# Attention keys laid out block-diagonally over 128 rows in an eight-core convolution, attention and mixture-of-experts kernel

## The chip, the cores and the metric

The kernel runs as one program on the eight cores of one Trainium2 chip. Each core takes four of the 32 images and works alone. The metric is the device time in microseconds of the slowest core. The profile below is of one execution and of the slowest core in it, core 6, unless a row says otherwise.

## The reference

What is computed, cut to what matters here (B, C, H, W = 32, 64, 56, 56; 8 heads of 8 channels; every input is float32):

```python
x = x + conv_ref(_ln_c(x), ...)            # pooled attention, below
t = _to_tokens(x)
t = t + ffn_ref(_ln_t(t), ...)             # t + mixture of 8 experts, top 2

# conv_ref
q = adaptive_avg_pool2d(x, 16, 16)
q = q + dwconv3x3(q, qconv_w, qconv_b)
q = (layernorm(q.reshape(b, c, -1).transpose(0, 2, 1), qnorm_g, qnorm_b) @ qw.T)
q = q.reshape(b, -1, HEADS, HD).transpose(0, 2, 1, 3)      # 256 queries a head
pools = concat of the same for grids of 11, 8, 6 and 4     # 237 keys
kv = (layernorm(pools) @ kvw.T).reshape(b, -1, 2, HEADS, HD)
k, v = kv split
attn = softmax(einsum('bhqd,bhkd->bhqk', q, k) * SCALE)
o = (einsum('bhqk,bhkd->bhqd', attn, v) -> b, 256, c) @ projw.T + projb
out = jax.image.resize(o on 16 x 16, (b, c, 56, 56), 'bilinear')
```

## The kernel before, in words

A core's four images are two pairs. In the code `p` is the pair and `b` the image in it; the two images of a pair stand beside each other on the 128 partitions.

**Order of the work.** Each engine runs a list of steps written out by hand: `ORDER_PE`, `ORDER_ACT`, `ORDER_DVE`, `ORDER_POOL` and `ORDER_SP`, then a body repeated per chunk and a tail. An engine takes its steps strictly in that order, and each step waits on semaphores for what it reads. The first part pools and normalises both pairs, does attention of pair 0 and then of pair 1. The second part runs over 14 chunks of 448 pixels (`resize`, `centre2`, `rows`, `first`, `second`), the experts; its first chunks are woven into the attention of pair 1.

**Attention of one image.** Its eight heads are numbered by `j` (0 to 3) and `g` (0 or 1).
- `sel` (TensorE) puts queries and keys of a head at rows 32j to 32j+31 of a PSUM bank, one bank for each `g`. Of the 32 rows, 24 hold three copies of the eight channels as high and low parts, so that the fp32r products keep their precision, and row 24+g holds a 1 or the negated maximum.
- `qk` copies each bank, 494 columns (256 queries, 238 keys), from PSUM into the tile `qk`: ScalarE takes g = 0 (L902), VectorE g = 1 (L1095), side by side.
- `score` (TensorE, L559) is two products for each of eight `n`: 32 rows of contraction, 128 queries stationary, 238 keys moving. The two PSUM banks 4 and 5 are used in turn.
- `max` (VectorE, L1127) reduces two heads at a time; product n waits for the maximum of n-2 (`wait_score`).
- `shift` transposes the maxima on TensorE, `add` (VectorE, L1134) adds them to the queries in place.
- `exp` (TensorE, L566), again two products of 32 rows for each `n`, now the keys stationary and 256 queries moving; `prob` (ScalarE, L926) takes the exponential out of PSUM.
- `pv` (TensorE, L748) multiplies with the values, `osum` copies the sums (L933), `recip` takes Ln and Exp of the denominators (ScalarE, L788 and L791), `onorm` multiplies (GpSimd, L801), `oproj` projects (TensorE, L812).

Around this stand `conv` (nine taps of a grid as products of 128 rows, L659), `evac` (ScalarE takes the pooled grids out of PSUM), `router` (L766), `share_exp`, a step of the routing of chunk 0 that ScalarE has ahead of `osum` of pair 1, and `weigh`/`gelu` of the experts.

## Time and profile before

| | us |
|---|---|
| three runs of the kernel | 261.39, 265.31, 266.4 |
| median | 265.31 |
| the profiled execution | 263.99 |
| its span on the slowest core, first to last instruction | 262.2 |
| its spans on all eight cores | 251.5 to 262.2 |

The span leaves 1.8 us of the profiled execution's own time outside it. Each row of a timeline gives start and duration in us from the start of the span, then engine, line, operation, output and inputs, shapes and count, and in brackets the idle time ahead of it with what ended it. PE is TensorE, PEld its weight loads, DVE VectorE, ACT ScalarE, POOL GpSimd. The granted clock is TensorE's: 1.00 is its upper level (2.4 GHz), 0.50 its lower (1.2 GHz).

### The profile page before, as it was taken

To read this page: it belongs to the slowest core of one execution; us is meant where nothing else is said; L and a number is where in the kernel's file an instruction comes from. 1 tells how busy PE (TensorE), PEld (TensorE's weight loads), DVE (VectorE), ACT (ScalarE), POOL (GpSimd) and SP (SyncE) were. 2 spreads that over 40 slices of the span, in tenths; PEclk is the share of its full clock that TensorE was granted. 3 is DMA by queue.
4 is the path that set the end of the run, shared out by engine and by line. 5 is a ranking of instruction groups with operands and counts; after the bars stand their busy time and mean duration, and the time that the engine had idled before them with its cause. 6 is when DMAs were issued, how large, how long until landed. Compare 5 with 4: busy or idle time off the path is not lost.

```text
span 262.2 us, 4825 instructions; the slowest of 8 cores (251.5 to 262.2 us)
## 1 busy us (share of the span) xinstructions
PE 242.8 (93%) x1488; PEld 151.3 (58%) x1488; DVE 184.3 (70%) x460; ACT 149.7 (57%) x342; POOL 98.3 (37%) x202
## 2 busy tenths in 40 slices
PE   4789999899988998989996999999999999999995
PEld 3789998688655875634534444464554465453331
DVE  0545887781347585265892689999999999987763
ACT  0544955231396053657662567777686786775761
POOL 5831350440003003435438234744555455456010
PEclk9999999856999555559998699999999999999999
DMA  5999700000000000043987163676577558578693
GB/s 121 242 306 297 233 4 1 0 2 0 0 0 2 0 0 2 4 142 82 191 249 213 69 209 103 194 277 184 175 253 246 187 213 283 157 237 276 179 332 133
DMA packets 16832, 38.02 MB, mean 145 GB/s; under 512 B 3316, under 2 KB 8868, under 8 KB 16680
## 3 DMA queue, kind: packets, MB, share of 16 engines
q1 hardware_dynamic: 16808, 37.72, 46.9%
q8 instruction: 12, 0.20, 0.3%
q14 instruction: 12, 0.10, 0.2%
HBM read 34.07 MB, written 3.65 MB: 144 GB/s over the span
## 4 chain that ended last, share of the span: by engine, by line
PE 69%; issue 9%; DVE 5%; POOL 5%; DMA 5%; ACT 4%; SPq 1%; POOLq 0%; DVEq 0%
PE ps L1282 15%; PE ps L1301 14%; PE ps L659 5%; PE ps L559 4%; PE ps L605 4%; PE ps L630 4%; PE ps L1228 4%; PE ps L1254 3%; PE ps L566 3%; PE ps L748 3%; PE ps L812 2%; DMA prob<-rows 2%; DMA xp<-in_x 2%; PE ps L1264 2%; POOL rstd L1456 2%
## 5 line engine op out<-in xcount | busy, mean ns | idle before, releaser
L1353 ACT ACTIVATE ps<-ps,b 128x448 f32<-128x448 f32 x112 | 62.3, 603 | 30.1 <-PE ps L1282 30.1
L1282 PE MATMUL ps<-us,w 64*128 64x448 f32 x224 | 56.2, 586 | 0.4 <-DVE prob L1438 0.4
L1301 PE MATMUL ps<-prob,w 128*64 128x448 f32 x224 | 50.3, 553 | 0.0
L1438 DVE TENSOR_TENSOR prob<-ps,early 128x448 f32<-128x448 f32 x56 | 32.5, 616 | 9.7 <-ACT ps L1353 9.0
L1438 DVE TENSOR_TENSOR prob<-ps,prob 128x448 f32<-128x448 f32 x56 | 32.4, 616 | 5.5 <-ACT ps L1353 4.9
L1282 PEld LDWEIGHTS ps<-us,w 64*128 64x128 f32 x224 | 21.9, 190 | 21.6 <-issue 18.0
L926 ACT ACTIVATE prob<-ps 119x512 f32<-119x512 f32 (+1 forms) x32 | 17.5, 597 | 22.8 <-PE ps L566 22.7
L1301 PEld LDWEIGHTS ps<-prob,w 128*64 128x64 f32 x224 | 14.1, 136 | 23.6 <-issue 18.8
L605 PE MATMUL ps<-center,xp 128*112 128x128 f32 x112 | 18.8, 330 | 6.2 <-DMA center<-in_k_center 3.5
L1456 POOL TENSOR_TENSOR rstd<-varr,misc 112x8 f32<-112x8 f32 x14 | 23.1, 1650 | 1.1
L1127 DVE TENSOR_REDUCE negmax<-ps 128x2 f32<-128x474 f32 x32 | 19.9, 645 | 4.7 <-PE ps L559 4.2
L605 PEld LDWEIGHTS ps<-center,xp 128*112 128x112 f32 x112 | 17.0, 224 | 7.0 <-DMA center<-in_k_center 3.5
L1228 PEld LDWEIGHTS ps<-center,xp 64*112 64x112 f32 x224 | 16.0, 201 | 5.6 <-DVE xp L1372 3.2
L559 PE MATMUL ps<-qk 32*128 32x238 f32 x64 | 17.2, 416 | 1.9 <-DVE negmax L1127 1.5
L1464 POOL TENSOR_TENSOR xp<-xp,us 128x448 f32<-128x448 f32 x14 | 15.9, 1134 | 7.8 <-ACT us L1346 7.8
L1071 DVE TENSOR_REDUCE ssq<-sq 112x8 f32<-112x512 f32 x14 | 9.4, 681 | 11.0 <-ACT sq L837 10.9
L1453 POOL TENSOR_TENSOR varr<-ssq,misc 112x8 f32<-112x8 f32 x14 | 2.9, 204 | 37.8 <-DVE ssq L1410 37.8
L1228 PE MATMUL ps<-center,xp 64*112 64x72 f32 x224 | 16.8, 285 | 0.2 <-DVE xp L1372 0.2
L559 PEld LDWEIGHTS ps<-qk 32*128 32x128 f32 x64 | 12.0, 262 | 5.8 <-issue 4.7
L659 PE MATMUL ps<-early,convm 128*128 128x256 f32 (+1 forms) x72 | 14.7, 364 | 0.0
L630 PE MATMUL ps<-poolm,xn 112*128 112x88 f32 (+3 forms) x112 | 14.7, 284 | 0.0
L630 PEld LDWEIGHTS ps<-poolm,xn 112*128 112x128 f32 x112 | 14.2, 202 | 0.7 <-issue 0.4
(130 smaller groups left out, 389.4 us busy)
## 6 DMA issues: line engine op xcount, KB each, us to landing
early<-rows SPq DMA_DIRECT2D x28, 448.0 KB, 5.0
prob<-rows SPq DMA_DIRECT2D x28, 448.0 KB, 5.6
xp<-in_x SPq DMA_DIRECT2D x14, 224.0 KB, 6.9
out_x<-xp SPq DMA_DIRECT2D x14, 224.0 KB, 2.5
prob<-in_k_resize SPq DMA_DIRECT2D x1, 1792.0 KB, 11.1
den<-parts_rows SPq DMA_DIRECT2D x4, 128.0 KB, 4.5
rows<-exact SPq DMA_DIRECT2D x28, 14.0 KB
poolm<-in_k_pool SPq DMA_DIRECT2D x2, 147.0 KB, 6.0
```

The source lines that it names most:

```text
L559: return nc.tensor.matmul(bank(score_bank(p, b, n), 128, NKE, 256 * g), qk[r, p, b, g, 128 * qt:128 * qt + 128], qk[r, p, b, g, NQ:NTE], s ...
L605: i = pe.matmul(bank(P_TOK[n % DEEP], TILE, 128, 128 * j), xp[:, p, at:at + TILE], center[:, 0:128], start=True, stop=True)
L630: i = pe.matmul(place.rearrange("p (a r) -> p a r", a=2)[:, :, 0:length], xn[:, (CHUNKS * p + k) % DEEP, 128 * j:128 * j + 128], poolm[:, ...
L659: pe.matmul(out, convm[:, a, tap, :], src[:, dy:dy + n, dx:dx + n], start=(tap == 0), stop=False)
L926: act.activation(prob[0:n, b, u, a, :, :].rearrange("p g q -> p (g q)"), bank(exp_bank(p, b, m), n, 2 * NQ), ACT.Exp, scale=SCALE).then_in ...
L1127: dve.tensor_reduce(negmax[:, b, qt, row:row + 2], src, AX_X, ALU.max, negate=True).then_inc(max_ready, 1)
L1228: i = pe.matmul(bank((P_FA, P_FB)[b], TILE, n, n * j), xp[r, p, at:at + TILE], center2[r, :], start=True, stop=True)
L1282: pe.matmul(bank(P_Z[u % 4], 128, CHUNK), w1[r, 128 * e:128 * e + 128], us[r, c % RING, :], start=True, stop=True).then_inc(z_ready, 1)
L1301: pe.matmul(ps[C * b:C * b + C, P_Y, 0:CHUNK], w2[:, e, :], hidc[:, u % HIDC, :], start=False, stop=(e == EPAIRS - 1), skip_group_check=Tr ...
L1353: act.activation(z, z, ACT.Gelu, bias=b1[:, u // 2:u // 2 + 1]).then_inc(hid_ready, 1)
L1438: dve.tensor_tensor(hidc[:, u % HIDC, :], bank(P_Z[u % 4], 128, CHUNK), weights[c % 2][:, u, :], ALU.mult).then_inc(hidc_ready, 1)
L1456: pool.tensor_tensor(rstd2[:, :], varr[:, :], misc[0:TILE, M_NEGHALF:M_NEGHALF + G], ALU.pow).then_inc(rstd2_ready, 1)
```

## The change

The keys get a tile of their own, `keys`, in which head `j` of a bank stands in its own 238 columns and is zero outside its own 32 rows. A product over all 128 rows with such a block gives the same sum as one over the 32 rows of the head. The queries get the tile `queries`. Two heads of one bank that lie beside each other are scored by one product with 476 moving columns, in place of two with 238.

```diff
+        queries = sb("queries", [128, PAIRS, 2, 2, NQ], F32R)
+        keys = sb("keys", [128, 2, 2, 4, NKE], F32R)
...
+        def score_part(n):
+            return n // 4, n // 2 % 2, n % 2
...
+        def scores(p, b, n):
+            qt, jj, g = score_part(n)
+            return nc.tensor.matmul(bank(score_bank(p, b, n), 128, 2 * NKE), queries[:, p, b, g, 128 * qt:128 * qt + 128],
+                                    keys[:, b, g, 2 * jj:2 * jj + 2, :].rearrange("p j n -> p (j n)"),
+                                    start=True, stop=True)
...
         def exp_head(p, b, n, g):
-            kt, r = n // 4, score_rows(n)
-            at = NQ + kt * KEYS[0]
-            return nc.tensor.matmul(bank(exp_bank(p, b, n), KEYS[kt], NQ, NQ * g), qk[r, p, b, g, at:at + KEYS[kt]],
-                                    qk[r, p, b, g, 0:NQ], start=True, stop=True)
+            kt, j = n // 4, n % 4
+            return nc.tensor.matmul(bank(exp_bank(p, b, n), KEYS[kt], NQ, NQ * g),
+                                    keys[:, b, g, j, kt * KEYS[0]:kt * KEYS[0] + KEYS[kt]],
+                                    queries[:, p, b, g, :], start=True, stop=True)
...
+        def copy_queries(p, b, g):
+            nc.scalar.activation(queries[:, p, b, g, :], bank(P_SEL[p][b][g], 128, NQ), ACT.Identity,
+                                 bias=misc[:, M_ONE + g:M_ONE + g + 1]).then_inc(qk0_ready, 1)
+
+
+        def spread_keys(p, b, g):
+
+
+            nc.vector.scalar_tensor_tensor(
+                out=keys[:, b, g, :, :], in0=bank(P_SEL[p][b][g], 128, NKE, NQ).unsqueeze(1).broadcast_to([128, 4, NKE]),
+                scalar=misc[:, M_ONE + g:M_ONE + g + 1],
+                in1=misc[:, M_HEAD:M_HEAD + 4].unsqueeze(2).broadcast_to([128, 4, NKE]), op0=ALU.add,
+                op1=ALU.mult).then_inc(qk1_ready, 1)
...
                     after(act, sel_ready, 2 * p + b + 1)
-                    act.activation(qk[:, p, b, 0, :], bank(P_SEL[p][b][0], 128, NTE), ACT.Identity,
-                                   bias=misc[:, M_ONE:M_ONE + 1]).then_inc(qk0_ready, 1)
+                    copy_queries(p, b, 1)
+                elif s[0] == "qk2":
+
+                    after(act, qk1_ready, 4 * p + 2 * s[2] + 1)
+                    copy_queries(p, s[2], 0)
...
                     after(dve, sel_ready, 2 * p + b + 1)
-                    dve.tensor_scalar(qk[:, p, b, 1, :], bank(P_SEL[p][b][1], 128, NTE), misc[:, M_ONE + 1:M_ONE + 2],
-                                      None, ALU.add).then_inc(qk1_ready, 1)
+                    after(dve, st_ready, 8 * (2 * (p - 1) + b + 1))
+                    spread_keys(p, b, 0)
+                elif s[0] == "qk2":
+
+                    after(dve, qk0_ready, 4 * p + 2 * s[2] + 1)
+                    spread_keys(p, s[2], 1)
```

The two engines now cross over: VectorE spreads the keys of bank g = 0 while ScalarE copies the queries of bank g = 1, then they change banks (step `qk2`), each behind a semaphore of the other. A score needs both copies and both spreads (`wait_score` waits for twice the old counts). `keys` has no index for the pair, so the spread for pair 1 also waits for the `exp` products of the same image of pair 0. `router` on TensorE waits for all eight copies. The mode `both`, which no list uses, is gone. In the lists `qk2` stands right behind each `qk`; in `ORDER_DVE` the last such pair also stands four steps earlier, ahead of `router` and three of the `max` steps.

VectorE, attention of pair 1, from the keys of its first image to the `add` of the first image. Before:

```order
L1095 TENSOR_SCALAR qk<-ps,misc 128x494
L1127 TENSOR_REDUCE negmax<-ps 128x2
L1102 STREAM_SHUFFLE den<-osum 128x512
L1127 TENSOR_REDUCE negmax<-ps 128x2 x2
L1102 STREAM_SHUFFLE den<-osum 128x512
L1127 TENSOR_REDUCE negmax<-ps 128x2 x2
L1143 COPY center<-ps 128x8
L1127 TENSOR_REDUCE negmax<-ps 128x2 x3
L1095 TENSOR_SCALAR qk<-ps,misc 128x494
L1134 TENSOR_TENSOR qk<-ps,qk 128x2x256
```

The same place after the change, where `L829` is the spread, `L1142` the maximum and `L1149` the `add`:

```order
L829 SCALAR_TENSOR_TENSOR keys<-ps,misc 128x952 x2
L1142 TENSOR_REDUCE negmax<-ps 128x2
L1117 STREAM_SHUFFLE den<-osum 128x512
L1142 TENSOR_REDUCE negmax<-ps 128x2 x2
L1117 STREAM_SHUFFLE den<-osum 128x512
L1142 TENSOR_REDUCE negmax<-ps 128x2 x2
L829 SCALAR_TENSOR_TENSOR keys<-ps,misc 128x952 x2
L1158 COPY center<-ps 128x8
L1142 TENSOR_REDUCE negmax<-ps 128x2 x3
L1149 TENSOR_TENSOR queries<-ps,queries 128x512
```

One instruction of 494 elements a partition became two of 952, and the second pair of them moved ahead of the router's copy and of three maxima.

ScalarE, from the query copy of the first image of pair 1 to the exponentials of that image; L788 and L791 are the Ln and Exp of a denominator, L933 is `osum`. Before:

```order
L902 ACTIVATE qk<-ps,misc 128x494
L926 ACTIVATE prob<-ps 118x512 x2
L788 ACTIVATE dlog<-den 128x512
L791 ACTIVATE drec<-dlog 128x512
L933 ACTIVATE osum<-ps 128x512
L902 ACTIVATE qk<-ps,misc 128x494
L788 ACTIVATE dlog<-den 128x512
L791 ACTIVATE drec<-dlog 128x512
```

After:

```order
L822 ACTIVATE queries<-ps,misc 128x256 x2
L937 ACTIVATE prob<-ps 118x512 x2
L781 ACTIVATE dlog<-den 128x512
L784 ACTIVATE drec<-dlog 128x512
L944 ACTIVATE osum<-ps 128x512
L822 ACTIVATE queries<-ps,misc 128x256 x2
L781 ACTIVATE dlog<-den 128x512
L784 ACTIVATE drec<-dlog 128x512
```

No row changed its place; what changed is that the second of each pair of copies waits for a spread on VectorE, with two exponentials, and later the last denominator, queued behind it.

TensorE, from the last scores of the first image of pair 1 (L559, after the change L562) over `oproj` and `shift` into the interleaved scores and `exp` products (L566, after the change L569). Before:

```order
L559 MATMUL ps<-qk 128x238 x6
L812 MATMUL ps<-wp,onorm 128x64 x8
L735 MATMUL ps<-eye,negmax 128x128 x2
L559 MATMUL ps<-qk 128x238 x4
L566 MATMUL ps<-qk 119x256 x4
L559 MATMUL ps<-qk 128x238 x4
```

After:

```order
L562 MATMUL ps<-keys,queries 128x476 x3
L805 MATMUL ps<-wp,onorm 128x64 x8
L728 MATMUL ps<-eye,negmax 128x128 x2
L562 MATMUL ps<-keys,queries 128x476 x2
L569 MATMUL ps<-queries,keys 119x256 x4
L562 MATMUL ps<-keys,queries 128x476 x2
```

Nothing moved; the score products are half as many and twice as wide.

## Rows read from the trace of the kernel before

**Rows 1.** The profile page: span, engine busy times, granted clock in 40 slices.

```profile
span 262.2 us, 4825 instructions; the slowest of 8 cores (251.5 to 262.2 us)
...
PE 242.8 (93%) x1488; PEld 151.3 (58%) x1488; DVE 184.3 (70%) x460; ACT 149.7 (57%) x342; POOL 98.3 (37%) x202
...
PEclk9999999856999555559998699999999999999999
```

**Rows 2.** The view of the cores: span and mean granted clock.

```profile
core 6: 262.2 us, clock 0.895
core 7: 255.7 us, clock 0.927
```

**Rows 3.** Three stretches of core 6: start:end, length, busy us by engine, clock.

```profile
50.30:63.70 13.40, 12.86 (x46) 10.10 (x46) 9.12 (x18) 3.26 (x6) 4.72 (x17) 0.50 0.00 1
...
84.50:118.00 33.50, 31.14 (x183) 21.12 (x182) 19.43 (x53) 13.80 (x25) 8.48 (x15) 0.50 0.08 29
...
142.40:149.00 6.60, 6.45 (x30) 3.70 (x30) 4.17 (x10) 2.69 (x5) 1.93 (x4) 0.50 0.45 182
```

**Rows 4.** Groups of VectorE and ScalarE, 44 to 120 us: busy us, mean ns.

```profile
L1127 DVE TENSOR_REDUCE negmax<-ps 128x2 f32<-128x474 f32 x32 | 19.9, 645 | 4.7 <-PE ps L559 4.2
L1095 DVE TENSOR_SCALAR qk<-ps,misc 128x494 fp32r<-128x494 f32 x4 | 2.9, 726 | 1.0 <-PE ps L701 1.0
L1134 DVE TENSOR_TENSOR qk<-ps,qk 128x512 fp32r<-128x512 f32 x4 | 2.8, 692 | 9.1 <-PE ps L735 9.1
...
L1363 DVE TENSOR_TENSOR osplit<-oall,osplit 128x256 fp32r<-128x256 f32 x1 | 0.4, 426 | 0.0
...
L902 ACT ACTIVATE qk<-ps,misc 128x494 fp32r<-128x494 f32 x4 | 2.7, 682 | 0.5 <-PE ps L701 0.5
```

**Rows 5.** Timeline: first keys of pair 0 and the scores that follow.

```profile
44.87 0.73 DVE L1095 TENSOR_SCALAR qk<-ps,misc 128x494 fp32r<-128x494 f32 x1 [0.23 <-PE ps L701]
...
45.81 0.51 PE L559 MATMUL ps<-qk 32*128 32x238 f32 x4
```

**Rows 6.** Timeline: first `add`, and the convolution products of pair 1.

```profile
54.19 0.69 DVE L1134 TENSOR_TENSOR qk<-ps,qk 128x512 fp32r<-128x512 f32 x1
...
59.54 6.25 PE L659 MATMUL ps<-early,convm 128*128 128x256 f32 x18
```

**Rows 7.** Timeline: from `pv` of pair 0's second image to `oproj`.

```profile
79.32 1.94 PE L748 MATMUL ps<-prob,val 119*32 119x256 f32 x32 [0.41 <-ACT prob L926]
...
83.72 0.63 ACT L791 ACTIVATE drec<-dlog 128x512 f32<-128x512 f32 x1
...
84.42 1.26 POOL L801 TENSOR_TENSOR onorm<-osum,drec 128x512 f32<-128x512 f32 x1 [1.56 <-ACT drec L791]
...
85.83 3.64 PE L812 MATMUL ps<-wp,onorm 128*128 128x64 f32 x16
```

**Rows 8.** Timeline of TensorE on core 6: attention of pair 1, first chunks.

```profile
90.69 0.85 PE L566 MATMUL ps<-qk 32*119 32x256 f32 x4
...
95.84 1.12 PE L1254 MATMUL ps<-resize,osplit 128*128 128x448 f32 x2
...
97.77 1.77 PE L1228 MATMUL ps<-center,xp 64*112 64x72 f32 x16 [0.23 <-DVE xp L1372]
...
99.47 0.79 PE L566 MATMUL ps<-qk 32*118 32x256 f32 x6
...
102.19 3.64 PE L748 MATMUL ps<-prob,val 119*32 119x256 f32 x32
...
113.86 3.64 PE L748 MATMUL ps<-prob,val 119*32 119x256 f32 x32 [1.17 <-ACT prob L926]
...
119.63 0.95 PE L1228 MATMUL ps<-center,xp 64*112 64x72 f32 x16
```

**Rows 9.** Timeline of TensorE on core 7: the same two `pv` steps.

```profile
103.19 3.64 PE L748 MATMUL ps<-prob,val 119*32 119x256 f32 x32
...
112.91 1.94 PE L748 MATMUL ps<-prob,val 119*32 119x256 f32 x32 [1.16 <-ACT prob L926]
```

More of the change, by code:

```diff
@@ L206 @@
     ("conv", 1, 3), ("max", 0, 1, 7), ("add", 0, 1), ("conv", 1, 4), ("conv", 1, 5), ("conv", 1, 6), ("conv", 1, 7),
[L207 to L209 removed]
+    ("conv", 1, 8), ("gn", 1), ("split", 1), ("qk", 1, 0), ("qk2", 1, 0), ("max", 1, 0, 0), ("den", 0, 0), ("max", 1, 0, 1),
+    ("max", 1, 0, 2), ("den", 0, 1), ("max", 1, 0, 3), ("max", 1, 0, 4), ("qk", 1, 1), ("qk2", 1, 1), ("router", 0, 0), ("max", 1, 0, 5),
+    ("max", 1, 0, 6), ("max", 1, 0, 7), ("add", 1, 0), ("max", 1, 1, 0), ("max", 1, 1, 1), ("oall", 0),
     ("max", 1, 1, 2), ("max", 1, 1, 3), ("max", 1, 1, 4), ("max", 1, 1, 5), ("split_attention", 0), ("max", 1, 1, 6),
@@ L352, in constants @@
     misc[:, M_UNIT] = 1
+    for j in range(4):
+        misc[32 * j:32 * j + 32, M_HEAD + j] = 1
     return {
@@ L589, in wait_exp @@
                 if b == 0 and n == 2:
-                    after(pe, qk1_ready, 4)
+                    after(pe, qk1_ready, 8)
         def stage1_pe(steps):
@@ L611, in stage1_pe @@
                     if s[0] == "hot":
-                        after(pe, qk0_ready, 2)
+                        after(pe, qk0_ready, 4)
                         pe.matmul(bank(P_IDLE, 128, CHUNK), center[:, 0:128], xp[:, 1, 0:CHUNK], start=True, stop=True)
@@ L694, in stage1_pe @@
                         after(pe, val_ready, 2)
-                        after(pe, qk0_ready, 2 + b)
-                        after(pe, qk1_ready, 2 + b)
+                        after(pe, qk0_ready, 2 * (2 + b))
+                        after(pe, qk1_ready, 2 * (2 + b))
                     for cols, hi, lo in ((slice(0, NQ), SEL_QH, SEL_QL), (slice(NQ, NTE), SEL_KH, SEL_KL)):
@@ L707, in stage1_pe @@
                     wait_score(p, b, n)
-                    score_head(p, b, n, 0)
-                    score_head(p, b, n, 1).then_inc(s_ready, 1)
+                    scores(p, b, n).then_inc(s_ready, 1)
                 elif s[0] == "exp":
@@ L732, in stage1_pe @@
                     if p == 0 and b == 0:
-                        after(pe, qk1_ready, 2)
+                        after(pe, qk1_ready, 4)
                     for qt in range(2):
@@ L764, in stage1_pe @@
                     pe.wait_ge(expert_in, EXPERT_IN)
-                    after(pe, qk0_ready, 4)
+                    after(pe, qk0_ready, 8)
                     pe.matmul(bank(P_ROUTER, 128, EXPERTS), center[:, 0:128], router[:, :], start=True,
```

46 lines of the change are left out of this document (14 added, 32 removed).

## The prediction

> **What bounds the kernel now.** I read the page first: TensorE is busy for 93% of the span, VectorE 70%, ScalarE 57% [rows 1]. So TensorE comes first, but its share hides at what clock it works. The line PEclk shows two dips, and the view by stretches gives them for core 6: 50.3 to 63.7 and 84.5 to 118 us at 0.50, and a third of 6.6 us at 142.4 [rows 3]. In the first two TensorE counts as busy for 12.86 of 13.40 and 31.14 of 33.50 us. Those 47 us are the attention of both pairs, and there every product takes twice as long as it needs at the upper level. The first dip begins in the scores of pair 0 and ends in the convolution products, which had by then run 4.3 us over all 128 rows (from 59.54 [rows 6]). The second begins among the scores of pair 1. In between, products of 128 or 119 rows hold the clock up. Full activity of 32-row strips did not lift it: from 90.69 to 95.84 the engine ran 26 `score` and `exp` products without a break [rows 8], at 0.50. That is what speaks for this change.
>
> The cores differ mainly by how long they stay low: core 6 takes 262.2 us at a mean of 0.895, core 7 255.7 at 0.927 [rows 2]. The slowest is the metric, so what low time is taken from it counts, and from the others only as far as they come next. What follows at 118 us is the experts, which the change does not touch; what shifts their start shifts the end.
>
> **First keys, pair 0.** Before, one VectorE instruction of 494 elements (0.73 us) and one of ScalarE (0.68) run side by side from 44.87, and the first score starts at 45.81 [rows 4, 5]. After, the first score needs two spreads of 952 elements in a row. No row shows a spread. 256 elements take 0.426 and 512 take 0.692 [rows 4], so 1.04 ns an element; 952 give 0.69 + 440 x 0.00104 = 1.15. The 512 row is the `add`, which also reads PSUM through a broadcast, so I take 1.15. The bounds are 0.9 (952 at the rate of the maximum, 474 in 0.645, with the fixed part once) and 2.1 (a pass of twice the time an element). Two spreads and two handoffs of 0.04 end at 47.3: **+1.5 us**. ScalarE's two copies of 256 (0.4 each, between half and all of the 0.68) lie beside the spreads, except where noted.
>
> **Second keys, pair 0.** The spreads stand between the sixth and seventh maximum on VectorE, and TensorE can be only two scores ahead of the maxima, so both lie on the path: 2.3 + 0.04 in place of 0.73, **+1.6**. The first `add` ends at 58.0 instead of 54.88 [rows 6]: +3.1 so far.
>
> **Scores, `exp` and convolution, pair 0.** From the `add` to the convolution's start takes 4.7 us (54.88 to 59.54), then the convolution 6.25 [rows 6]. The long pause for the spreads will have taken the clock down here too, so I leave 4.7: two half products of 238 columns and one of 476 stream the same columns. But these products now fill the array, so the low level ends earlier relative to the work. Before it took 4.3 us of full-row products; counted from 58.0 that falls about at the convolution's start. Its 18 products are then nearly all at the upper level. 6.25 with 4.3 at the low level is 4.1 all high; I take 4.4, between 4.1 and 6.25. **-1.8**. Pair 0 is left at +1.3.
>
> **First keys, pair 1.** ScalarE's second copy waits for a spread, and two exponentials are queued behind it, for which `pv` waits at 79.32 [rows 7]. Two copies of 0.4 and a wait of 1.15 - 0.4 replace 0.68: **+1.0** with handoffs, out of 0.9 to 1.6.
>
> **Second keys, pair 1.** This is the dearest place. `oproj` at 85.83 needs the last `onorm` (84.42 to 85.68), that the Exp of 83.72, that the Ln ahead of it [rows 7]. In ScalarE's list these two stand behind the last query copy, which now waits for a spread, which stands on VectorE behind the fifth maximum. With the 1.0 of before: `pv` ends at 82.3, the third maximum at 83.3, shuffle of the sums 84.1, two maxima 85.3, spread 86.5, copy 86.9, Ln and Exp 88.2, `onorm` 89.5, `oproj` 89.7. That is 3.9 later than 85.83, the 1.0 included, so **+2.9** more. The router's product waits for the same copies and three scores are behind it, but they are done by 89. The pause also makes sure that `oproj` runs at the lower level, at 3.64 us as before.
>
> **Scores and `exp`, pair 1.** Four `exp` products take 0.85 in a row, but six take 0.79 where three strips follow each other [rows 8], so strips do overlap there. After the change none can: +0.5 at that place, nothing in the rest, where 14 `exp` of 0.213 (0.85 / 4) and 12 `score` of 0.198 (by their columns) sum to 5.4 against 5.15 measured (90.69 to 95.84): +0.7 in all. Against this the clock should rise 4 to 5 us after the `add`, within this section, and its last 1 to 1.5 us, halved, run high: -0.6. **0** with rounding.
>
> The Trainium skill, "TensorE: Matmul & The Clock Gate", section "Part 3: Packing small matmuls", has products in distinct 32-row groups run concurrently and reports 3.07 times for four of them. Were it so for neighbouring strips throughout, the section would have run in half of its serial 5.4 us and the change would cost 2.7 more, 264.7 in the sum; the trace bears the rule out at the six products alone.
>
> **From there to the end of attention.** If the clock is high from here, each step is priced by its twin at the other level: `centre2` 0.95 for 1.77, `pv` 1.94 for 3.64 [rows 8, 9], `resize` (1.12) and `shift` (0.7) together 0.8 less. The first `pv` cannot bring all of its 1.7, since ScalarE has `share_exp` ahead of `osum`, at the end of a chain of small VectorE and GpSimd steps that no clock shortens; I count 1.1. Sum -2.7. From the end of the first `pv` to the end of the second core 6, low throughout, takes 117.50 - 105.83 = 11.7 us, core 7, high, 114.85 - 106.83 = 8.0 [rows 8, 9]: -3.6. Together **-6.3** on core 6, but only -2.7 on core 7.
>
> **Sum.** Core 6: +1.3 + 3.9 + 0 - 6.3 = -1.1, 261.1 us. Core 7: +1.3 + 3.9 - 2.7 = +2.5, 258.2. Core 6 also holds the third low stretch, worth half of 6.6, which follows an idle time of TensorE that the change leaves and which may fall to any core. So the slowest ends between 258.2 and 261.1; I take 260.2, and with the 1.8 outside the span **262.0 us**, against the profiled execution's 263.99. The median of the runs, 265.31, is 1.3 above that execution. About 2% is what a measurement of this kernel can tell from no change, so the borders are 260.0 and 270.6.
>
> **The rivals.**
>
> A, *the clock hardly falls at all*. For it: full rows at the upper level count for more, and the falls stood in stretches of strips. Against it: the spreads leave TensorE with little for 5 to 7 us at four places. Then pair 0 is at 0 instead of +1.3, `oproj` and `shift` bring 2.0, the section after them 1.1 (bounded by eight maxima of 0.645), and the third low stretch may go: 262.0 - 1.3 - 2.0 - 1.1 - 1.6 = 256 us. Chance 0.2.
>
> B, *the clock does not rise, and only the spreads are left*. Place: the interleaved scores and `exp` products of both pairs. For it: TensorE was busy there before and stayed low, and the first `pv` of core 6, 119 rows and 3.64 us long, did not lift it either [rows 8]. Against it: the convolution did. Then nothing pays: 264.0 + 3.1 + 3.9 + 0.7 = 271.7 us, slower by over 2%. It decides if the level stays low to the second `pv` on the slowest core. The Trainium skill, "TensorE: Matmul & The Clock Gate", section "Part 1: The HAM clock gate", says that a monitor sets the clock by how busy TensorE has been lately; taken by that alone, strips would be as good as full rows, and the change could not alter the level. The busy, low stretch of [rows 3] speaks against reading it so, which keeps B at 0.13.
>
> C, *a spread takes 2.1 us*. Two spreads on each of the first two places, and 1 or 2 in the others: some +6, 268 us. The `add` row speaks against it. Chance 0.07.
>
> D, *the forecast's case with one more fall*. The pause after the first keys of pair 1 may take the clock down before `pv` there: +1.7, and a late fall again somewhere +1 to 3: 264 to 267. Chance 0.15.
>
> **How the numbers follow.** The forecast's case, 258 to 264 with 262 likeliest, has 0.45; A 0.2, B 0.13, C 0.07, D 0.15. The range takes in A, D and C and stops short of B: 255.5 to 270. Faster by over 2%: all of A and a fifth of the forecast's case, 0.29. Slower by over 2%: B and a little of C, 0.15. Within 2%: 0.56.
>
> **What would show it.** Spreads of 1.1 to 1.2 us in pairs; the first `add` 3 us later; `oproj` behind an `onorm` that waits for ScalarE, some 4 us later against `pv`; `centre2` of chunk 0 near 1 us and the first `pv` of pair 1 near 2 on every core. If the mean clock rises above 0.95 on all cores, A holds; if the stretch of pair 1 stays at 0.50 to its end, B. What would make me wrong is above all how soon the clock follows the fuller products: each core has its own luck there, and the slowest counts.

## The result, and the profile after

| | median, us | runs from to | profiled execution | span |
|---|---|---|---|---|
| before, on the same chip | 264.55 | 261.39 to 266.4 | 263.99 | 262.2 |
| after | 272.7 | 268.76 to 275.53 | 273.85 | 271.9 |

The change makes the kernel slower: the ratio is 1.027, with a 95% interval of 1.020 to 1.035. The medians take in every run, the ratios here and below only the fast ones (a run counts as slow when it is more than 1.5% above the fastest of its kernel, or when one die is more than 1% behind the other), so that a ratio need not be the quotient of two medians; both profiled executions above count as slow. The prediction of 262.0 us was wrong, and 272.7 lies above its range. The page of the changed kernel, to be laid beside [rows 1]:

```profile
span 271.9 us, 4771 instructions; the slowest of 8 cores (260.0 to 271.9 us)
...
PE 241.7 (89%) x1456; PEld 149.3 (55%) x1456; DVE 192.0 (71%) x464; ACT 150.7 (55%) x346; POOL 98.9 (36%) x202
...
PEclk9999999559997579757997599999999999999999
```

TensorE is busy for 1 us less than before in a span that is 10 us longer: what came on top is waiting. The clock line has four dips (the second is two stretches, as the view below shows), where [rows 1] had two and a hint of a third; so the low time is in other places now. The cores, beside [rows 2]; 5 is the slowest now:

```profile
core 1: 260.0 us, clock 0.940
...
core 5: 271.9 us, clock 0.906
core 7: 266.1 us, clock 0.942
```

The mean clocks are what they were (0.904 to 0.942 over all cores, against 0.895 to 0.933). The view by stretches shows where the low time of core 5 lies, with the columns of [rows 3]:

```profile
47.90:61.30 13.40, 10.91 (x38) 7.63 (x38) 9.29 (x17) 2.81 (x12) 5.52 (x19) 0.50 0.00 0
81.90:85.30 3.40, 3.40 (x30) 1.40 (x33) 1.83 (x4) 1.26 (x2) 0.42 (x1) 0.50 0.02 5
88.70:98.90 10.20, 8.05 (x30) 6.56 (x30) 6.06 (x10) 1.92 (x4) 1.27 (x1) 0.50 0.00 0
112.70:126.20 13.50, 12.44 (x79) 7.87 (x81) 4.53 (x17) 7.10 (x14) 5.22 (x11) 0.50 0.34 104
146.90:156.90 10.00, 9.58 (x46) 7.25 (x46) 3.66 (x8) 3.29 (x8) 3.33 (x9) 0.50 0.54 185
```

Before, the two long stretches were full of work: 12.86 of 13.40 us and 31.14 of 33.50 [rows 3]. Now the first has 2.5 us without any, the third 2.2, and the fifth is one that on most cores did not exist: six of the eight have one of 7 to 10 us there, where before only core 6 did.

**Where the time went.** From the trace of each core I took the starts and ends of the steps. The first column of differences, that of the two slowest cores, adds up to that of the spans, 9.7 us; the medians need not add up.

| stretch | core 6 before | core 5 after | difference | median of 8 cores | predicted |
|---|---|---|---|---|---|
| start of the first selection product | 44.10 | 43.64 | -0.5 | | |
| from there to the end of the first `add` | 10.78 | 15.95 | +5.2 | +5.2 | +3.1 |
| to the end of the convolution of pair 1 | 10.91 | 8.15 | -2.8 | -2.6 | -1.8 |
| to the first selection product of pair 1 | 10.85 | 10.70 | -0.2 | -0.2 | 0 |
| to the start of `pv` of pair 0's second image | 2.68 | 4.03 | +1.4 | +1.1 | +1.0 |
| that `pv` | 1.94 | 3.31 | +1.4 | +1.2 | 0 |
| its end to `oproj` | 4.57 | 7.16 | +2.6 | +2.7 | +2.9 |
| `oproj` to the first `resize` | 10.01 | 9.63 | -0.4 | -0.3 | 0 |
| first `resize` to the end of the first `pv` of pair 1 | 9.99 | 6.79 | -3.2 | -3.2 | -2.7 |
| to the end of the second `pv` | 11.67 | 12.61 | +0.9 | +2.8 | -3.6 |
| from there to the end | 144.71 | 149.98 | +5.3 | +7.1 | 0 |

The table is not that of one odd execution: the kernel of the fourth experiment below is the changed one up to the second `oproj`, and there the medians come out close to these (15.6 us to the first `add`, 7.2 to `oproj`, 6.8 and 11.4 in the two stretches around the `pv` of pair 1).

The groups of VectorE, 43 to 125 us, beside [rows 4]:

```profile
L1142 DVE TENSOR_REDUCE negmax<-ps 128x2 f32<-128x474 f32 x32 | 19.8, 646 | 8.1 <-PE ps L562 7.8
...
L829 DVE SCALAR_TENSOR_TENSOR keys<-ps,misc 128x952 fp32r<-128x952 f32 x8 | 9.3, 1202 | 1.1 <-PE ps L705 1.1
```

A spread takes 1.20 us, 1.16 where two stand in a row; the estimate was 1.15. So rival C, a spread of 2.1 us, is out, and what remains is what TensorE does meanwhile. The timeline of core 5 about the keys of pair 0 (start, duration, instruction, and in brackets the idle time ahead and what ended it), beside [rows 5, 6]:

```profile
44.42 2.33 DVE L829 SCALAR_TENSOR_TENSOR keys<-ps,misc 128x952 fp32r<-128x952 f32 x2 [0.23 <-PE ps L705]
...
46.89 0.67 PE L562 MATMUL ps<-keys,queries 128*128 128x476 f32 x2 [1.47 <-DVE keys L829]
...
47.40 2.99 PE L634 MATMUL ps<-poolm,xn 112*128 112x88 f32 x15
...
54.46 2.32 DVE L829 SCALAR_TENSOR_TENSOR keys<-ps,misc 128x952 fp32r<-128x952 f32 x2
...
58.90 0.69 DVE L1149 TENSOR_TENSOR queries<-ps,queries 128x512 fp32r<-128x512 f32 x1
...
63.68 4.05 PE L663 MATMUL ps<-early,convm 128*128 128x256 f32 x18
```

TensorE waits 1.47 us for the spread, and 1 us later, at 47.9, its clock goes down, within products over 112 rows that follow. Before the change these ran at the upper level; the row of that kernel, from the timeline of TensorE on core 6:

```profile
46.26 2.02 PE L630 MATMUL ps<-poolm,xn 112*128 112x88 f32 x16
```

15 of them now take 2.99 us, 16 took 2.02. The fall itself is not new, only earlier: on seven cores it comes 2.7 to 5.1 us after the first selection product, where before it came 5.9 to 8.8 us after it, among the scores and on five of the eight cores without a wait of over 0.6 us in that stretch. This is the first part of what the prediction left out: a wait costs its length and then a stretch of products at 1.2 GHz, which here are not scores at all.

Pair 1, from `pv` of pair 0's second image to `oproj`, beside [rows 7]:

```profile
82.47 3.31 PE L741 MATMUL ps<-prob,val 119*32 119x256 f32 x32
...
88.56 2.32 DVE L829 SCALAR_TENSOR_TENSOR keys<-ps,misc 128x952 fp32r<-128x952 f32 x2
...
89.79 0.47 ACT L822 ACTIVATE queries<-ps,misc 128x256 fp32r<-128x256 f32 x1 [2.42 <-DVE keys L829]
...
90.41 0.57 PE L759 MATMUL ps<-router,center 128*128 128x8 f32 x2 [2.92 <-ACT queries L822]
...
90.81 0.63 ACT L784 ACTIVATE drec<-dlog 128x512 f32<-128x512 f32 x1
...
91.52 1.27 POOL L794 TENSOR_TENSOR onorm<-osum,drec 128x512 f32<-128x512 f32 x1 [5.36 <-ACT drec L784]
...
92.94 3.64 PE L805 MATMUL ps<-wp,onorm 128*128 128x64 f32 x16
```

The chain is the one that the prediction named: spread, query copy, Ln and Exp, `onorm`, `oproj`. The brackets are to be read from below: `onorm` waited 5.36 us for the Exp, the copy 2.42 for the spread, and TensorE 2.92 for the copy, since `router` waits for it too.

The first chunks, beside [rows 8, 9]:

```profile
104.26 1.01 PE L1243 MATMUL ps<-center,xp 64*112 64x72 f32 x16 [0.18 <-DVE xp L1387]
...
107.42 1.94 PE L741 MATMUL ps<-prob,val 119*32 119x256 f32 x32
...
111.44 0.61 PE L1279 MATMUL ps<-eye,sq 112*128 112x112 f32 x4 [1.47 <-DVE sq L1440]
...
113.91 1.77 PE L1243 MATMUL ps<-center,xp 64*112 64x72 f32 x16
...
118.33 3.64 PE L741 MATMUL ps<-prob,val 119*32 119x256 f32 x32 [0.75 <-ACT prob L937]
...
147.32 3.64 PE L805 MATMUL ps<-wp,onorm 128*128 128x64 f32 x16 [3.28 <-POOL onorm L794]
```

The clock does rise where the forecast had it: `centre2` of chunk 0 takes 1.01 us, the first `pv` 1.94. But then TensorE runs ahead of the others and waits for 1.47 us; at 112.7 the clock falls, and `centre2` of chunk 1 and the second `pv` take their low times, as on core 6 before. The last row is the second `oproj`: 3.28 us of waiting ahead of it, and low until 156.9.

The same wait did not take the clock down everywhere. All eight cores have it, 1.46 to 1.49 us at the same place; on five the clock falls 3.3 to 4.3 us after the end of the first `pv`, on cores 1, 6 and 7 it stays up. Core 7:

```profile
100.20:140.50 40.30, 32.79 (x246) 17.56 (x244) 28.67 (x89) 24.57 (x50) 17.52 (x33) 1.00 0.49 109
...
110.05 0.60 PE L1279 MATMUL ps<-eye,sq 112*128 112x112 f32 x4 [1.48 <-DVE sq L1440]
...
115.54 1.94 PE L741 MATMUL ps<-prob,val 119*32 119x256 f32 x32 [0.94 <-ACT prob L937]
```

Those three take 9.5 us from the end of one `pv` of pair 1 to the end of the other, the five 12.2 to 12.6. So the waiting alone accounts for 9.5 where core 7 had taken 8.0 before, and the fall for some 3 us more on the cores that it meets. Which cores it meets, no run here separates.

What TensorE waited for at 111 us is in the chain of work (start, duration, instruction):

```profile
104.26 1.02 PE ps L1243 x16
105.31 0.61 ACT sq L1329
105.94 0.70 DVE ssq L1425
106.99 1.68 POOL rstd L1471
...
109.67 0.22 POOL top L1485
110.20 0.22 ACT top L960
111.13 0.56 POOL pick L1496 x2
112.51 0.45 POOL share L1510
```

This is the routing of chunk 0: from the squares over the reciprocal root on GpSimd and the choice of experts to their shares. TensorE's clock changes none of it.

### The profile page after: what moved, and what is told of

It reads as the page before. It is cut to its first block, busy times and chain, and to the rows that moved or that the text cites. A ratio compares the mean times of both kernels' runs of the same rounds, so it can differ in the third digit from the quotient of the medians.

```text
span 271.9 us, 4771 instructions; the slowest of 8 cores (260.0 to 271.9 us)
## 1 busy us (share of the span) xinstructions
PE 241.7 (89%) x1456; PEld 149.3 (55%) x1456; DVE 192.0 (71%) x464; ACT 150.7 (55%) x346; POOL 98.9 (36%) x202
## 4 chain that ended last, share of the span: by engine, by line
PE 52%; issue 18%; POOL 11%; DVE 10%; DMA 4%; ACT 4%; SPq 0%; POOLq 0%; DVEq 0%
PE ps L1297 11%; PE ps L1316 10%; PE ps L663 4%; PE ps L562 4%; PE ps L634 4%; POOL rstd L1471 4%; PE ps L609 3%; DMA prob<-rows 2%; DVE keys L829 2%; PE ps L1243 2%; DVE negmax L1142 2%; PE ps L741 2%; PE ps L569 2%; DMA misc<-in_k_misc 2%; PE ps L1269 2%
## 5 line engine op out<-in xcount | busy, mean ns | idle before, releaser
L1297 PE MATMUL ps<-us,w 64*128 64x448 f32 x224 | 58.0, 592 | 1.2 <-DVE prob L1453 1.1
L1297 PEld LDWEIGHTS ps<-us,w 64*128 64x128 f32 x224 | 23.0, 192 | 22.8 <-issue 18.4
L1142 DVE TENSOR_REDUCE negmax<-ps 128x2 f32<-128x474 f32 x32 | 19.8, 646 | 8.1 <-PE ps L562 7.8
L609 PE MATMUL ps<-center,xp 128*112 128x128 f32 x112 | 17.2, 309 | 5.3 <-DMA center<-in_k_center 3.8
L562 PE MATMUL ps<-keys,queries 128*128 128x476 f32 x32 | 16.0, 569 | 6.3 <-DVE negmax L1142 2.9
L609 PEld LDWEIGHTS ps<-center,xp 128*112 128x112 f32 x112 | 15.4, 204 | 6.1 <-DMA center<-in_k_center 3.8
L794 POOL TENSOR_TENSOR onorm<-osum,drec 128x512 f32<-128x512 f32 x2 | 2.5, 1271 | 32.3 <-ACT drec L784 32.3
L569 PE MATMUL ps<-queries,keys 128*119 128x256 f32 (+1 forms) x64 | 13.0, 325 | 0.6 <-ACT prob L937 0.4
```

The lines of the kernel that those rows point to most:

```text
L562: return nc.tensor.matmul(bank(score_bank(p, b, n), 128, 2 * NKE), queries[:, p, b, g, 128 * qt:128 * qt + 128], keys[:, b, g, 2 * jj:2 * ...
L569: return nc.tensor.matmul(bank(exp_bank(p, b, n), KEYS[kt], NQ, NQ * g), keys[:, b, g, j, kt * KEYS[0]:kt * KEYS[0] + KEYS[kt]], queries[: ...
L609: i = pe.matmul(bank(P_TOK[n % DEEP], TILE, 128, 128 * j), xp[:, p, at:at + TILE], center[:, 0:128], start=True, stop=True)
L1142: dve.tensor_reduce(negmax[:, b, qt, row:row + 33:32], src, AX_X, ALU.max, negate=True).then_inc(max_ready, 1)
L1297: pe.matmul(bank(P_Z[u % 4], 128, CHUNK), w1[r, 128 * e:128 * e + 128], us[r, c % RING, :], start=True, stop=True).then_inc(z_ready, 1)
```

## The experiments

Two theories stood after the result. **Theory 1**: the products themselves gain from full rows, and the loss is the preparation of the keys, together with what TensorE's waits for it, and the waits further on, cost in clock. **Theory 2**: the full-row products themselves cost, since they no longer overlap in strips, and the low clock is theirs. Each run names the kernel before that ran beside it on the same chip.

**Strips again, with the new preparation.** Of the changed kernel, the score and `exp` products are put back to strips of 32 rows, with the pairs of heads and the reading of the maxima that go with them:

```diff
...
-            return nc.tensor.matmul(bank(score_bank(p, b, n), 128, 2 * NKE), queries[:, p, b, g, 128 * qt:128 * qt + 128],
-                                    keys[:, b, g, 2 * jj:2 * jj + 2, :].rearrange("p j n -> p (j n)"),
...
+            r = slice(32 * j, 32 * j + 32)
+            for g in range(2):
+                i = nc.tensor.matmul(bank(score_bank(p, b, n), 128, NKE, 256 * g), queries[r, p, b, g, 128 * qt:128 * qt + 128],
+                                     keys[r, b, g, j, :], start=True, stop=True)
...
```

> The changed kernel with its keys still spread by VectorE over four blocks, but scores and exp products again as strips of 32 rows (the diagonal blocks alone are read; pairing, columns and maxima as before the change). Theory 1, the preparation costs: what made the changed kernel slower is the 8 spreads and the waits around them, and the full rows give a little back (convolution of pair 1 about 2.5 us sooner against the first add, the step from resize 0 to the end of the first pv about 3 us shorter, most of it lost again in the routing chain). Then strips with spreads are as slow as the changed kernel or slower: 1.03 to 1.045 of before. Theory 2, the full-row products cost, because strips ran side by side: 1.00 to 1.01 of before.

Measured: 273.42 us against 262.26, ratio 1.045 (1.037 to 1.053). The mean clocks are 0.887 to 0.904; on the median core 0.895, against 0.920 in the changed kernel and 0.925 before.

```profile
PEclk9999998555896755589998699999999999999999
...
109.49 1.77 PE L1246 MATMUL ps<-center,xp 64*112 64x72 f32 x16 [0.22 <-DVE xp L1390]
...
113.91 3.64 PE L744 MATMUL ps<-prob,val 119*32 119x256 f32 x32
```

From the first selection product to the end of the second `pv` of pair 1 it takes 81.2 us (median of the cores) against 76.95 in the changed kernel and 71.33 before. So with the same preparation the full-row products are worth 4 us there, and Theory 2 has the wrong sign. The rows of the slowest core, 3, show where: `centre2` of chunk 0 and the first `pv` of pair 1 are low again. By the clock records of the two traces the clock rises 7.8 to 10.4 us before the end of that `pv` on every core with full rows, and between 0.3 before and 1.1 after it on every core with strips. After the attention the strips take 2.7 us less than the changed kernel (medians 144.7 and 147.4), so that there a part of the gain of the full rows is lost again.

**A spread of one block.** The spread writes a quarter of its columns; the other three heads of a bank have keys of zero, so three heads in four have no real scores (GpSimd sets the tile to zero at the start):

```diff
-                out=keys[:, b, g, :, :], in0=bank(P_SEL[p][b][g], 128, NKE, NQ).unsqueeze(1).broadcast_to([128, 4, NKE]),
+                out=keys[:, b, g, 0, :], in0=bank(P_SEL[p][b][g], 128, NKE, NQ),
...
-                in1=misc[:, M_HEAD:M_HEAD + 4].unsqueeze(2).broadcast_to([128, 4, NKE]), op0=ALU.add,
+                in1=misc[:, M_HEAD:M_HEAD + 1].broadcast_to([128, NKE]), op0=ALU.add,
```

> The changed kernel, but each spread writes only the first of its four blocks (238 elements in place of 952); the other three stay zero from a fill at the start, so three of four heads have no keys in the output. Products, waits and orders are those of the changed kernel. Theory 1: with two short instructions of about 0.42 us in place of the old copy of 0.73 the waits vanish and what the full rows give remains: first add about 11 us after the first sel (changed kernel 15.9, before 10.7), oproj about 5.5 us after pv of pair 0 (7.2; 4.6), 0.97 to 0.99 of before. Theory 2: still 1.02 or more.

Measured: 265.29 against 262.26, ratio 1.010 (1.002 to 1.018). The preparation of pair 0 is back to its length before (first selection product to first `add` 10.55 us against 10.69 before and 15.91 after), so the size of the spread explains those 5.2 us whole, the lost clock included; one core of eight, whose clock was down before the spread began, took 14.97. But the kernel is still not faster than the one before, which missed the expectation. The clock line of the slowest core shows why:

```profile
PEclk9999999979997599689995999999999999999999
```

Low slices are left at `oproj` of pair 0 (`pv` end to `oproj` 6.41 us, since the last query copy still stands behind five maxima and ahead of the Ln), at the routing of chunk 0 (from the end of the first `pv` of pair 1 to the end of `centre2` of chunk 1, 5.73 us against 3.33 before; the one core whose clock stayed up took 5.17, so most of that is the wait itself), and at the second `oproj`.

**The second keys of pair 1 out of the denominator's way.** `router` and `oproj` get a PSUM bank of their own, 3. With that the last `qk` and `qk2` of VectorE can go back to where `qk` stood, and on ScalarE the last denominator goes ahead of them; `router` waits for the copies and spreads of pair 0 alone:

```diff
-         P_GCEN, P_GVAR, P_OPROJ = (4, P_POOL), (5, P_TOK[0]), P_TOK[0]
+         P_GCEN, P_GVAR, P_OPROJ = (4, P_POOL), (5, P_TOK[0]), P_IDLE
...
-         P_ROUTER = P_TOK[0]
+         P_ROUTER = P_IDLE
...
-    ("prob", 0, 1, 6), ("prob", 0, 1, 7), ("recip", 0, 0), ("osum", 0, 1), ("qk", 1, 1), ("qk2", 1, 1), ("recip", 0, 1),
+    ("prob", 0, 1, 6), ("prob", 0, 1, 7), ("recip", 0, 0), ("osum", 0, 1), ("recip", 0, 1), ("qk", 1, 1), ("qk2", 1, 1),
```

> The changed kernel with router and first oproj in PSUM bank 3 in place of bank 7, so that the keys of the last image need not leave bank 7 first: the last two spreads go back behind the maxima, next to oproj, and Ln and Exp of the last denominator go ahead of the last query copies. Nothing else changes. Theory 1: oproj starts 4.6 to 5.4 us after pv of pair 0 (7.2 in the changed kernel), some 2 us of the slowdown are gone: 1.015 to 1.02 of before. Rival: later chains (routing of chunk 0, the sums through DRAM) absorb it: 1.027 as the changed kernel.

Measured: 270.12 against 262.26, ratio 1.020 (1.011 to 1.029). `pv` end to `oproj` is 4.71 us, 2.5 less than in the changed kernel and 0.1 more than before: that step of the prediction, +2.9, was the order of the lists and the shared bank. Of the whole time only some 0.7% is seen, and the interval overlaps that of the changed kernel.

**Filling products ahead of the second `oproj`.** Four products whose result nobody reads stand where TensorE would wait, 3.3 us on the slowest core:

```diff
+                    for _ in range(4):
+                        pe.matmul(bank(P_FC, 128, 384), center[:, 0:128],
+                                  convm[:, 0, 0:3, :].rearrange("p t c -> p (t c)"), start=True, stop=True)
                     project(1, P_FC)
```

> The changed kernel with four more products of 128 rows and 384 columns on TensorE right ahead of the second oproj, where it sits idle for about 3 us on six cores; their result is overwritten. Theory: the idle time there takes the clock down for 6.8 us after it, worth about 3 us on the slowest core; with the filling that stretch is gone, 1.015 of before. Rival: the low stretch comes from what was before it or costs nothing, 1.027 or, with 2.6 us of work more where the wait is short, 1.03.

Measured: 269.16 against 262.26, ratio 1.025 (1.016 to 1.033), less of a gain than expected, and by itself not to be told from the changed kernel. The mechanism is there all the same: the low stretch behind the second `oproj` is gone on every core, and from `oproj` to the start of the seventeenth Gelu of the experts it takes 4.09 us against 6.93 (4.17 before).

**One block and three places filled; bank 3 and the same places filled.** The filling products stand in TensorE's list ahead of the places where it waits: two ahead of `back` of chunk 0, one ahead of the second `pv` of pair 1, four ahead of the second `oproj`:

```diff
-    ("exp", 1, 1, 1), ("exp", 1, 1, 2), ("exp", 1, 1, 3), ("pv", 1, 0, 0), ("pv", 1, 0, 1), ("resize", 1), ("back", 0),
+    ("exp", 1, 1, 1), ("exp", 1, 1, 2), ("exp", 1, 1, 3), ("pv", 1, 0, 0), ("pv", 1, 0, 1), ("resize", 1), ("fill", 3, 2), ("back", 0),
...
+    ("fill", 3, 1), ("pv", 1, 1, 0), ("pv", 1, 1, 1), ("open", 0), ("back", 1), ("first", 0, 0), ("centre2", 2), ("first", 0, 1),
```

> The kernel of e2 (changed kernel, only one of four key blocks is written, three of four heads have no keys) with TensorE's idle times after the first pv of pair 1 filled: two products of 128 rows and 384 columns ahead of back 0, one ahead of the second pv, four ahead of the second oproj, results overwritten. e2 saved 1.8 us up to the end of attention against before and lost 4.5 from there to the end. Theory 1: the loss is the lower clock level after TensorE's waits (routing chain of chunk 0, denominators through DRAM). Filled, the second pv takes 1.9 us on all cores, the rest after it about 141 us as before, 0.985 to 1.00 of before. Rival: the waits themselves cost, their length does not change, and 1.01 stays.

> e3 (the changed kernel with router and first oproj in bank 3) with the same fillings as e5; nothing is left out of the result. Theory 1: 1.005 to 1.015 of before, since the first keys of both images of pair 0 still cost 5 us. Rival (fillings do nothing): 1.02 as e3.

Measured, both beside the same kernel before at 260.9: with one block 257.36, ratio 0.988 (0.978 to 0.998); with the full spreads and bank 3 261.98, ratio 1.007 (1.002 to 1.012). The second `pv` of pair 1 now takes 1.94 us in both. The 4.6 us between them are the price of the spreads and of the waits for them (the first has them small but keeps the lists and the bank of the changed kernel). The fills are worth 2.2% with one block (1.010 to 0.988, intervals apart) and 1.3% with bank 3 (1.020 to 1.007, intervals that just touch). On the side of Theory 1 this says that the loss has two parts, the spreads and the clock behind waits; how much of the first is clock as well, the next run shows.

**Filled at the keys as well.** The last kernel with two filling products more ahead of each of the three score steps that wait for a spread:

```diff
-    ("proj", 0), ("normalize", 1, 3), ("value", 0), ("sel", 0, 0), ("normalize", 1, 4), ("score", 0, 0, 0),
+    ("proj", 0), ("normalize", 1, 3), ("value", 0), ("sel", 0, 0), ("normalize", 1, 4), ("fill", 3, 2), ("score", 0, 0, 0),
...
+    ("sel", 0, 1), ("score", 0, 0, 4), ("score", 0, 0, 5), ("score", 0, 0, 6), ("score", 0, 0, 7), ("fill", 6, 2), ("score", 0, 1, 0),
...
+    ("exp", 0, 1, 6), ("exp", 0, 1, 7), ("fill", 3, 2), ("score", 1, 0, 0), ("score", 1, 0, 1), ("pv", 0, 1, 0), ("pv", 0, 1, 1),
```

> e6 with fillings also in the waits for the spreads: two products ahead of the first score of pair 0, two ahead of the first score of its second image, two ahead of the first score of pair 1. Theory: of the 5.2 us that the way from the first sel to the first add takes longer in the changed kernel, 3.1 are the spreads themselves and about 2 the lower level under the normalise and sel products after the first wait; filled, that way takes about 14 us instead of 15.9, and 1.00 to 1.01 of before remains. Rival: the level falls all the same, the fillings delay the scores, 1.02.

Measured: 257.39 against 260.9, ratio 0.987 (0.976 to 0.999), better than the 1.00 to 1.01 expected. Its page:

```profile
span 254.3 us, 4822 instructions; the slowest of 8 cores (250.5 to 254.3 us)
...
PEclk9999999999999779999999999999999999999999
```

One dip is left of the five low stretches, and all cores have 0.985 to 0.987. TensorE's timeline on core 1, the slowest:

```profile
44.83 1.49 PE L643 MATMUL ps<-convm,center 128*128 128x384 f32 x4
...
46.45 0.68 PE L562 MATMUL ps<-keys,queries 128*128 128x476 f32 x2
46.96 1.92 PE L634 MATMUL ps<-poolm,xn 112*128 112x88 f32 x16
...
99.99 1.94 PE L747 MATMUL ps<-prob,val 119*32 119x256 f32 x32
...
102.37 1.45 PE L643 MATMUL ps<-convm,center 128*128 128x384 f32 x4
...
109.51 1.94 PE L747 MATMUL ps<-prob,val 119*32 119x256 f32 x32 [0.29 <-ACT prob L947]
```

Each filling product shows as two records, so two of them as x4. The wait for the spread is still there; it is only spent at work, and the 16 products behind it take 1.92 us where they took 3. From the first selection product to the first `add` it is 13.41 us on every core: 2.7 above the kernel before (predicted +3.1), against 5.2 in the changed kernel. So 2.5 of those 5.2 us were clock. The 2.7 are the spreads, less what the clock gives back: it stays up here, while in the kernel before it was down for the last 2 to 5 us of this way.

**The kernel before with the fills at its second `oproj`.** Three filling products, nothing else:

```diff
+                    for _ in range(3):
+                        pe.matmul(bank(P_FC, 128, 384), center[:, 0:128],
+                                  convm[:, 0, 0:3, :].rearrange("p t c -> p (t c)"), start=True, stop=True)
                     project(1, P_FC)
```

> The kernel before, with three filling products ahead of the second oproj alone. If the low stretch after that wait costs time before the change as well (one core in eight had it in the profile), 0.99 of before; if not, 1.00, or 1.005 where the filling is longer than the wait.

Measured: 260.02 against 260.9, ratio 0.999 (0.994 to 1.004). Fills there are worth nothing to a kernel whose clock falls there on one core of eight. The gain of the kernel ahead is not the filling of this place as such.

**The filled kernel with strips.** The edit of the first experiment, made in the kernel with bank 3 and all the fills.

> e7 (bank 3, fillings in all waits) with scores and exp products as strips of 32 rows again; spreads, waits, orders and fillings as in e7. Theory: the fillings alone do not hold the clock, because the strips themselves let it fall; convolution of pair 1 again about 6 us, first pv of pair 1 at the low level, 1.02 to 1.035 of before against 0.987 of e7. Rival: the fillings did it all, and strips with fillings are at 0.98 to 1.00.

Measured: 268.46 against 263.18, ratio 1.023 (1.015 to 1.032), mean clocks of 0.920 to 0.941. TensorE's clock, and the convolution products:

```profile
PEclk9999999955897955599999999999999999999999
...
63.32 7.03 PE L672 MATMUL ps<-early,convm 128*128 128x256 f32 x18
```

Same preparation, same lists, same fills, and only the form of the score and `exp` products differs: both attention sections are low again, the convolution starts low (7.03 us against 4.05), and the whole is 3.7% longer than with full rows (1.023 against 0.987, intervals apart). This is the cleanest measure of what the change set out to do, and it is a gain. It does not tell the 32 or 128 rows from the other difference in form, scores of 238 or 476 columns a product; the `exp` products have 256 in both.

**The changed kernel with all the fills, lists and banks as they are.**

> The changed kernel as it was (router and first oproj in bank 7, its own orders), with the fillings of e7 alone. Theory: of the 2.7 to 4.5% between the changed kernel and e7 the fillings are worth about 3% and bank 3 the 2.5 us ahead of the first oproj: 0.995 to 1.005 of before. Rival: without bank 3 the low level returns at the first oproj and stays, 1.015 or more.

Measured: 262.45 against 263.18, ratio 0.998 (0.994 to 1.003); clocks 0.971 to 0.980. Against 1.027 without fills, 13 filling products bring back 2.9%, all that the change had cost. The bank and the order of the lists would make the rest of the way to 0.987; in the traces `pv` end to `oproj` is 7.25 us here and 4.69 there, but the intervals of the two ratios overlap.

**More fills.** The kernel of 0.987 with one product more ahead of `router` and one ahead of the seventh score of pair 1's first image, and three in place of four ahead of the second `oproj`:

```diff
-    ("score", 1, 0, 2), ("sel", 1, 1), ("score", 1, 0, 3), ("score", 1, 0, 4), ("router", 0, 0), ("score", 1, 0, 5),
-    ("score", 1, 0, 6), ("score", 1, 0, 7), ("oproj", 0), ("shift", 1, 0), ("score", 1, 1, 0), ("score", 1, 1, 1),
+    ("score", 1, 0, 2), ("sel", 1, 1), ("score", 1, 0, 3), ("score", 1, 0, 4), ("fill", 6, 1), ("router", 0, 0), ("score", 1, 0, 5),
+    ("fill", 6, 1), ("score", 1, 0, 6), ("score", 1, 0, 7), ("oproj", 0), ("shift", 1, 0), ("score", 1, 1, 0), ("score", 1, 1, 1),
...
-                        for _ in range(4):
+                        for _ in range(3):
```

> e7 with one filling product more ahead of the router's product and one ahead of the seventh score of pair 1, where the last low stretch begins (85 to 92 us), and three instead of four ahead of the second oproj, which started 0.7 us later for them. If the stretch goes, first oproj and shift take 1.6 us less and 0.980 of before is reached; if it stays, 0.985.

Measured: 258.71 against 263.18, ratio 0.985 (0.976 to 0.994).

```profile
PEclk9999999999999999999995999999999999999999
```

The clocks are 0.987 to 1.000. From the first `oproj` to the first `resize` it takes 7.96 us against 9.58, the 1.6 that were expected, but the whole is at 0.985, where it was expected if that stretch stayed, and not at 0.980. The one low slice is behind the second `oproj`, on one core of eight, on which TensorE still waited 1.64 us after three fills. With both it stands beside the version ahead of it, from which the interval does not part it; both beat the changed kernel, and the kernel before by 1.3 and 1.5%, with intervals that end at 0.999 and 0.994.

## Why the prediction was wrong, point by point

- **The keys of pair 0, +3.1**: the mechanism was right, the size was not. With the clock up the way is 2.7 longer (the filled kernel), but the whole is +5.2. The working priced all that stands beside a spread by its duration before; it did not ask what the clock does after TensorE's wait. 2.5 us were mis-sized there. The lower bound of a spread, 0.9, does not come out of the row that it names: the maximum's 0.645 for 474, with the fixed 0.16 of the two VectorE rows, gives 1.13 for 952. Nothing in the sum rested on it.
- **Scores, `exp` and convolution of pair 0, -1.8**: right in kind, -2.6 to -2.8 in size. The clock was up at the convolution's start on every core, 4.05 us for the 4.4 taken. With strips and the same fills it was not (7.03 us), so the form of the products decided it here.
- **First keys of pair 1, +1.0**: the start of `pv` came 1.1 us later, as worked out. The `pv` itself grew from 1.94 to 3.12 us (medians), which was rival D's first half.
- **Second keys of pair 1, +2.9**: +2.7, by the chain named. The experiment with bank 3 took 2.5 of it away.
- **Scores and `exp` of pair 1, 0**: -0.3. A loss of overlap, which I had put at +0.7, is not seen in the time: with the same fills this way takes 10.03 us with strips and 9.58 with full rows, though at different clocks, so overlap by itself is not measured. The Trainium skill's "TensorE: Matmul & The Clock Gate", "Part 3: Packing small matmuls", from which the prediction had estimated 2.7, is not shown by these rows either.
- **The end of attention, -6.3**: this step failed. Its first half holds, -3.2 for -2.7, with `centre2` at 1.01 and `pv` at 1.94. The second half, -3.6 between the two `pv` of pair 1, was taken from core 7, high but for its first 0.6 us, as though a high clock ahead of it guaranteed one behind it. It is +0.9 between the slowest cores and +2.8 in the median; the fastest cores took 8.0 us there before (three of them 8.0 to 8.4), and now none comes under 9.5. What ends last there is the routing of chunk 0, 9.3 us from one `centre2` to the next on any core at the upper level. A faster TensorE comes to it earlier and waits, for 1.47 us on every core. Where the clock stays up, the stretch is 9.5 and not 8.0; where it falls, on five cores, the products after it take twice their time and it is 12.2 to 12.6. So the 3.2 gained ahead are gone in that wait and behind it.
- **After the attention, 0**: this step failed too, and it is the largest sum: +5.3 on the slowest core, +7.1 in the median. "What shifts their start shifts the end" took the rest as rigid. It is not: the reciprocal of the sums comes 9.4 us after the last `pv` for 7.6, its way through DRAM to `onorm` takes 2.1 more (medians 13.0 and 10.9), TensorE waits up to 3.3 us ahead of the second `oproj`, and then works low for 7 to 10 us. The first of these is the fall at the routing, carried on: on the three cores that it spared the reciprocal comes after 7.8 us. The prediction had seen one low stretch at the second `oproj`, on core 6, and priced it at half of its 6.6 us; it said that the stretch may fall to any core, but did not count that five more could get it.

**The rivals.** A was the nearest in the filled kernels, not in this one: with the clock hardly falling they take 257.4 and 258.7, where A gave 256. B predicted 271.7, close to what was measured, but by another mechanism: the clock did rise with the full rows, on every core. What happened is nearest to D, the forecast's case with one more fall, though D gave 264 to 267. There were falls at three places instead of one: in the first `pv` of the table, behind the routing of chunk 0, and behind the second `oproj`. Its price of 1 to 3 us each was right, its number was not. The dearest of them followed 3.28 us of waiting, with 10 us at 1.2 GHz behind. Such a fall behind a wait is what the Trainium skill, "TensorE: Matmul & The Clock Gate", section "HAM oscillation — how this bites in real kernels", tells of a kernel that waits for a DMA between short bursts. The rows here agree for the 3.28 us; behind the 1.47 us for another engine the clock fell on five cores of eight.

**What stays open.** Filled to the full, the kernel still takes 1.4 us longer from the last `pv` to the end than before (141.7 against 140.3), of which the fills ahead of the second `oproj`, which delay it by 0.7, are a part. The way of the denominators through DRAM varies between 9 and 13 us from core to core; why it does, no run here separates. Its 2.1 us more in the changed kernel look like that variation and not like a result of the change: in the fourth experiment, whose kernel is the same up to there, the median is 11.0, with the changed kernel's lists and all fills 11.1, and 12.4 in the version with more fills, whose clock hardly falls. So up to 2 of the 7.1 us after the attention are not shown to be the change's. What decides whether the clock falls behind a wait of 1.5 us stays open too.

## What to carry to other kernels

An edit that makes TensorE's products faster or lengthens what they wait for is to be priced by TensorE's waits after it, not by its work: for each wait that appears or grows, count its length and then, as a risk and not a certainty, half of the low time that may follow it (3 us here, on five cores of eight). A few filling products over all rows in a wait that can't be removed cost little and were worth 2.9% here, as much as the change had cost. And measure the product's form and its preparation apart: with everything else equal full rows won 3.7%, while their preparation and its waits lost more.

## What the runs showed of the hardware

26 products of 32 rows without a break stayed at 0.50 [rows 8], and with the same lists and fills strips left the cores at 0.920 to 0.941 where full rows had 0.985 to 0.987. On core 5 waits of 1.5 us (ending at 46.9 and 111.4) and of 3.3 us (147.3) were each followed by a low stretch of 10 to 13.5 us, though products of 64 to 128 rows stood ahead of them and behind; the one at 111.4 was on all eight cores and the clock fell on five. With the waits filled by work of 128 rows, four records in 1.49 us, those low stretches were gone. A VectorE operation of two float32 inputs, one read from PSUM and both broadcast, took 1.20 us for 952 elements, 1.26 ns for one all told.
